# A Mamba block with a mixture of experts, fp32, 16 sequences: step sizes, B and C made token-wise in one product, Softplus in one activation, the loop written out, other places for every stage

**Profile.** How to read it: one execution, slowest core, us unless ns; L and a number is a source line. 1 busy time by engine, 2 the same in 40 slices (tenths; PEclk the granted TensorE clock), 3 DMA queues, 4 the chain that set the end, 5 groups by cost and what they waited for, 6 DMA issues and landing times.

```text
span 1485.6 us, 29999 instructions
## 1 busy us (share of the span) xinstructions
PE 1360.0 (92%) x9314; PEld 1246.4 (84%) x9314; DVE 1243.0 (84%) x1580; ACT 1214.3 (82%) x2087; POOL 1274.1 (86%) x657
## 2 busy tenths in 40 slices
PE   2599999989999899998999989998999989999998
PEld 2488998979899798987989889897898979889887
DVE  3398988988989798887988978898888977889896
ACT  3788888788887788887888877888888778887874
POOL 3689899888988889898898989989799887989996
PEclk8699999999999999999999999999999999999999
DMA  5733443433434343443433434443343433434342
GB/s 131 179 98 115 118 130 104 124 105 111 124 111 122 100 115 118 114 121 102 121 111 111 123 101 120 121 122 103 105 129 104 124 103 109 121 105 121 120 122 71
DMA packets 184577, 171.21 MB, mean 115 GB/s; under 512 B 42672, under 2 KB 167632, under 8 KB 184400
## 3 DMA queue, kind: packets, MB, share of 16 engines
q1 hardware_dynamic: 150608, 121.86, 28.3%
q10 hardware_dynamic: 33792, 47.20, 11.5%
HBM read 163.72 MB, written 5.24 MB: 114 GB/s over the span
## 4 chain that ended last, share of the span: by engine, by line
PE 48%; issue 16%; ACT 15%; POOL 13%; DVE 5%; ACTq 2%; DMA 1%; SPq 0%; DVEq 0%; POOLq 0%
PE pair_ps L868 21%; PE out_ps L987 11%; PE front_ps L868 7%; POOL state L472 7%; PE turn_ps L949 5%; ACT L562 4%; ACT decay L562 4%; PE out_ps L997 4%; POOL state L481 3%; POOL moe L487 2%; ACT L570 2%; DVE u L786 2%; ACT L628 1%; ACT moe L570 1%; ACTq L545 1%
## 5 line engine op out<-in xcount | busy, mean ns | idle before, releaser
L769 DVE TENSOR_TENSOR_SCAN state<-decay,state 128x512 f32<-128x512 f32 x512 | 613.2, 1213 | 111.8 <-ACT decay L562 88.6
L472 POOL TENSOR_TENSOR state<-du,b_rep 128x1024 f32<-128x1024 f32 x256 | 610.6, 2388 | 86.8 <-DVE u L786 86.6
L562 ACT ACTIVATE decay<-dt,neg_a 128x255 f32<-128x255 f32 x1024 | 440.1, 467 | 65.2 <-DVE state L769 57.1
L987 PE MATMUL out_ps<-w_down,moe 128*128 128x256 f32 x1536 | 359.5, 380 | 0.5 <-POOL moe L487 0.5
L987 PEld LDWEIGHTS out_ps<-w_down,moe 128*128 128x128 f32 x1536 | 282.8, 190 | 34.8 <-issue 0.7
L487 POOL TENSOR_TENSOR moe<-moe,rw_rep 128x512 f32<-128x512 f32 x192 | 261.7, 1363 | 49.1 <-DVE moe L793 32.3
L949 PE MATMUL turn_ps<-ident,state 128*128 128x128 f32 x1280 | 175.7, 278 | 72.4 <-DVE state L769 38.0
L868 PE MATMUL pair_ps<-xnT_hi,w_up_hi 128*128 128x256 f32 x768 | 231.3, 301 | 7.7 <-ACT moe L570 4.9
L868 PE MATMUL pair_ps<-xnT_hi,w_gate_hi 128*128 128x256 f32 x768 | 235.9, 307 | 1.2 <-DVE moe L793 1.1
L481 POOL TENSOR_TENSOR state<-state,c_rep 128x1024 f32<-128x1024 f32 x96 | 228.1, 2376 | 9.8 <-DVE state L769 8.5
L949 PEld LDWEIGHTS turn_ps<-ident,state 128*128 128x128 f32 x1280 | 144.5, 142 | 102.3 <-issue 54.1
(11 more groups left out here) (100 smaller groups left out, 2214.6 us busy)
## 6 DMA issues: line engine op xcount, KB each, us to landing
w_down<-in_L_ffn_w_down_dram SPq DMA_DIRECT2D x384, 128.0 KB, 2.5
b_rep<-b_dram ACTq DMA_DIRECT2D x128, 256.0 KB, 3.3
rw_rep<-rw_dram SPq DMA_DIRECT2D x256, 96.0 KB, 2.5
rw_rep<-rw_dram SPq DMA_DIRECT2D x256, 64.0 KB, 2.7
c_rep<-b_dram ACTq DMA_DIRECT2D x96, 128.0 KB, 3.0
rw_rep<-rw_dram SPq DMA_DIRECT2D x256, 32.0 KB, 2.4
x_in<-L_attn_input_states_dram SPq DMA_DIRECT2D x16, 256.0 KB, 3.8
res<-L_attn_input_states_dram SPq DMA_DIRECT2D x16, 256.0 KB, 3.8
```

Of the source, the lines that this page charges most:

```text
L472: pool.tensor_tensor(state[:, n % STATES, :, :], du2[:, q, :, :], b_rep[:, n // BCH % 2, n % BCH, :][:, None, :].broadcast_to([P, ET, T]), ...
L562: last = act.activation(decay[:, h, j, 1:T], dt[:, q, e, 1:T], ACT.Exp, scale=neg_a[:, e, n:n + 1])
L769: dve.tensor_tensor_scan(x, decay[:, h, :, :].rearrange("p e t -> p (e t)"), x, 0.0, ALU.mult, ALU.add).then_inc(scanned, 1)
L987: last = pe.matmul(out_ps[:, c, :], moe[:, p % RING, j, c * P:(c + 1) * P], w_down[:, p % RING, j, :], start=(p == 0 and j == 0 and c == 0 ...
```

**Starting point.**

| | before |
|---|---|
| median of three runs | 1488.14 us (1485.0 to 1488.45) |
| profiled execution | 1487.38 us, span 1485.6 us |
| TensorE busy, weight loads | 1360.0 us (92%), 1246.4 us |
| GpSimd busy | 1274.1 us (86%) |
| VectorE busy | 1243.0 us (84%) |
| ScalarE busy | 1214.3 us (82%) |
| DMA, mean | 115 GB/s |
| DMA of instructions, two queues | 1.39 and 0.75 MB |
| chain of waits by engine | TensorE 48%, issue 16%, ScalarE 15%, GpSimd 13%, VectorE 5% |
| granted TensorE clock | 0.98 of full speed |

**Reference program.**

```python
# x: (16, 256, 256); E = 512 channels, N = 16 states, R = 128, 32 experts of 96, top 8
xn = layernorm(x)
hidden, gate = split(einsum('blh,he->bel', xn, W_in))
hidden = silu(causal_depthwise_conv4(hidden) + conv_bias)
dt, Bm, Cm = split(einsum('ble,ed->bld', hidden^T, W_x), [R, R + N])      # 128 + 16 + 16 columns
dts = softplus(einsum('blr,re->ble', dt, W_dt) + b_dt)
dA  = exp(dts[..., None] * -exp(A_log));  dBu = dts * Bm * hidden
state = dA_t * state + dBu_t;  ys_t = sum_n state * C_t                  # scan over 256 tokens
mamba = ((ys + hidden * D) * silu(gate)) @ W_out
moe   = sum_e w_e * (silu(xn @ w_gate[e]) * (xn @ w_up[e])) @ w_down[e]  # w_e: softmax, top 8, normed
out   = x + mamba + moe
```

**Modification.**

`low`, `bcT` and `C` of a block become `low` and `lowT`. Before, 128 + 32 rows were made channel-wise in two sets of four products, and the C part turned back to tokens by a product with the identity. After, 160 columns are made token-wise in eight products, copied to `low_tok` and `c_tok`, and both turned channel-wise by four transposes. The softplus was max(x, 0) + ln(1 + exp(-|x|)) from Relu, Abs, Exp, Ln and an addition on GpSimd; it is one Identity with bias, then one Softplus. The loop of seven passes is written out on all engines, the GpSimd head goes through the same places as all, and the places change throughout.

```diff
-    FRONT = ["xnT", "hid0", "hid1", "logits", "weightsT", "low", "dt0", "dt1", "C"]
+    FRONT = ["xnT", "hid0", "hid1", "logits", "weightsT", "low", "lowT", "dt0", "dt1"]
...
-    UNIT_AT = [6, 6, 9, 21, 22, 31, 37, 42, 46, 51, 55, 55, 55, 70, 77, 81, 87, 92, 101, 102, 112, 115, 121, 121]
-    OUT_AT = [37, 37, 51, 59, 66, 88, 90, 101, 118, 123, 137, 139]
-    TURN_AT = [Q * (n + 1) + 1 for n in BY_TURN]
...
-    PE_FRONT = {'xnT': -109, 'hid0': -99, 'hid1': -92, 'logits': -87, 'weightsT': -63, 'low': -51, 'dt0': -41, 'dt1': -29, 'C': -25}
-    GATE_AT = (46, 55)
...
-    SILU_AT = [-1, 10, 25, 33, 48, 51, 61, 72, 92, 92, 112, 113]
-    SCALAR_FRONT = {'xnT': -115, 'hid0': -108, 'hid1': -99, 'weightsT': -68, 'low': -53, 'dt0': -42, 'dt1': -30, 'C': -9}
-    CONV_SILU_AT, ROUTER_EXP_AT, EXP_AT, SOFTPLUS_AT, FIRST_AT, SKIP_AT = (-68, -81, -30, -24, 7, 16)
-    GATE_SILU_AT = (51, 60)
...
-    ADD_AT = [Q * (n + 1) + 1 for n in BY_TURN]
-    ROW_ADD_AT = [Q * (n + 2) + 0 for n in BY_ROW]
...
-    ROW_MUL_AT = [Q * (n + 1) + -8 for n in BY_ROW]
-    RSTD_AT, TAP_SUM_AT, STEP_INPUT_AT, GATED_AT = (-125, -90, -22, 144)
+    UNIT_AT = [0, 2, 8, 24, 30, 33, 42, 44, 47, 55, 55, 56, 56, 61, 70, 84, 87, 102, 102, 107, 107, 112, 119, 119]
+    OUT_AT = [39, 41, 51, 57, 59, 92, 94, 105, 114, 125, 145, 146]
+    TURN_AT = [[9, 14], [19, 21], [32, 32], [48, 50], [69, 70], [81, 81], [99, 102], [109, 110], [119, 119], [126, 126]]
...
+    PE_FRONT = {'xnT': -109, 'hid0': -99, 'hid1': -94, 'logits': -85, 'weightsT': -66, 'low': -51, 'lowT': -47, 'dt0': -40, 'dt1': -26}
+    GATE_AT = [44, 56]
...
+    SILU_AT = [-2, 13, 24, 36, 44, 48, 63, 75, 92, 95, 112, 115]
+    SCALAR_FRONT = {'xnT': -115, 'hid0': -107, 'hid1': -99, 'weightsT': -64, 'low': -53, 'lowT': -50, 'dt0': -44, 'dt1': -32}
+    CONV_SILU_AT, ROUTER_EXP_AT, SOFTPLUS_AT, FIRST_AT, SKIP_AT = [-66, -86, -23, 4, 19]
+    GATE_SILU_AT = [46, 62]
...
+    ADD_AT = [[23, 27], [36, 37], [52, 59], [72, 74], [81, 93], [101, 109], [113, 116], [123, 126], [130, 132]]
+    ROW_ADD_AT = [32, 49, 68, 83, 102, 120]
...
+    ROW_MUL_AT = [19, 33, 54, 59, 83, 91]
+    RSTD_AT, TAP_SUM_AT, STEP_INPUT_AT, GATED_AT = [-125, -93, -18, 141]
...
-            main(0, 0, True, False)
-            with eng.Fori(0, (BLOCKS - 2) // 2) as g:
-                main(2 * g + 1, 1, False, False)
-                main(2 * g + 2, 0, False, False)
-            main(BLOCKS - 1, 1, False, True)
+            for i in range(BLOCKS):
+                main(i, i % 2, i == 0, i == BLOCKS - 1)
...
-                pool.wait_ge(soft_step, 2 * i + 2)
-                pool.tensor_tensor(dt[:, q, :, :], conv[:, q, :, :], tmp[:, q, :, :], ALU.add).then_inc(dt_ready, 1)
...
-                    act.activation(low[:, :], front_ps[:, 0, :], ACT.Copy)
+                    act.activation(low_tok[:, :, :], front_ps[:, :, 0:R], ACT.Copy)
+                    act.activation(c_tok[:, q, :, :], front_ps[:, :, R:R + 2 * NS], ACT.Copy).then_inc(front_read_a, 1)
+                elif name == "lowT":
+                    act.activation(low, front_ps[:, 0, :], ACT.Copy)
...
-                        act.activation(conv[:, q, e + j, :], front_ps[:, j, :], ACT.Relu, bias=b_dt[:, e + j:e + j + 1])
-                        last = act.activation(tmp[:, q, e + j, :], front_ps[:, j, :], ACT.Abs, bias=b_dt[:, e + j:e + j + 1])
+                        last = act.activation(conv[:, q, e + j, :], front_ps[:, j, :], ACT.Identity, bias=b_dt[:, e + j:e + j + 1])
...
-                act.activation(tmp[:, q, :, :], tmp[:, q, :, :], ACT.Exp, scale=-1.0).then_inc(soft_step, 1)
...
-                act.activation(tmp[:, q, :, :], tmp[:, q, :, :], ACT.Ln, bias=1.0).then_inc(soft_step, 1)
+                act.activation(dt[:, q, :, :], conv[:, q, :, :], ACT.Softplus).then_inc(dt_ready, 1)
...
-                    for e in range(ET):
-                        last = pe.matmul(front_ps[:, 0, :], w_x[:, e, 0:R], u2[:, q, e, :], start=(e == 0), stop=(e == ET - 1))
-                    for e in range(ET):
-                        last = pe.matmul(front_ps[0:2 * NS, 1, :], w_x[:, e, R:R + 2 * NS], u2[:, q, e, :],
-                                         start=(e == 0), stop=(e == ET - 1))
-                elif name == "C":
-                    pe.wait_ge(front_read_a, read_a(i, "dt1"))
                     for c in range(TT):
-                        last = pe.matmul(front_ps[:, 0, c * 2 * NS:(c + 1) * 2 * NS], bcT[:, c * P:(c + 1) * P],
-                                         ident[0:2 * NS, 0:2 * NS], start=True, stop=True)
+                        for e in range(ET):
+                            last = pe.matmul(front_ps[:, c, 0:R + 2 * NS], u2[:, q, e, c * P:(c + 1) * P], w_x[:, e, :],
+                                             start=(e == 0), stop=(e == ET - 1))
+                elif name == "lowT":
+                    pe.wait_ge(front_read_a, read_a(i, "low"))
+                    for c in range(TT):
+                        pe.transpose(front_ps[:, 0, c * P:(c + 1) * P], low_tok[:, c, :], ident[:, :])
+                        last = pe.transpose(front_ps[0:2 * NS, 1, c * P:(c + 1) * P], c_tok[:, q, c, :], ident[:, :])
```

More of the change, by code:

```diff
@@ L73, in build @@
     UNITS = [(2 * g + k % 2, k // 2) for g in range(PAIRS // 2) for k in range(4)]
-    UNIT_AT = [6, 6, 9, 21, 22, 31, 37, 42, 46, 51, 55, 55, 55, 70, 77, 81, 87, 92, 101, 102, 112, 115, 121, 121]
-    OUT_AT = [37, 37, 51, 59, 66, 88, 90, 101, 118, 123, 137, 139]
-    TURN_AT = [Q * (n + 1) + 1 for n in BY_TURN]
-    TURN_GAP = 0
-    TURN_Y_AT, PROJECT_AT = (135, 159)
-    PE_FRONT = {'xnT': -109, 'hid0': -99, 'hid1': -92, 'logits': -87, 'weightsT': -63, 'low': -51, 'dt0': -41, 'dt1': -29, 'C': -25}
@@ L80, in build @@
-    GATE_AT = (46, 55)
-    SILU_AT = [-1, 10, 25, 33, 48, 51, 61, 72, 92, 92, 112, 113]
-    SCALAR_FRONT = {'xnT': -115, 'hid0': -108, 'hid1': -99, 'weightsT': -68, 'low': -53, 'dt0': -42, 'dt1': -30, 'C': -9}
-    CONV_SILU_AT, ROUTER_EXP_AT, EXP_AT, SOFTPLUS_AT, FIRST_AT, SKIP_AT = (-68, -81, -30, -24, 7, 16)
-    GATE_SILU_AT = (51, 60)
-    MUL_AT = [14, 22, 38, 48, 58, 60, 80, 87, 106, 108, 121, 125]
-    ADD_AT = [Q * (n + 1) + 1 for n in BY_TURN]
-    ROW_ADD_AT = [Q * (n + 2) + 0 for n in BY_ROW]
@@ L92, in build @@
-    STATS_AT, NORMED_AT, LO_AT, LOGITS_AT, ROUTE_AT, TAPS0_AT, TAPS1_AT, SUM_AT, TOTAL_AT = (-123, -115, -112, -85, -67, -98, -92, 135, 159)
-    WEIGH_AT = [14, 18, 44, 49, 57, 59, 78, 87, 99, 109, 121, 133]
-    ROW_MUL_AT = [Q * (n + 1) + -8 for n in BY_ROW]
-    RSTD_AT, TAP_SUM_AT, STEP_INPUT_AT, GATED_AT = (-125, -90, -22, 144)
+    UNIT_AT = [0, 2, 8, 24, 30, 33, 42, 44, 47, 55, 55, 56, 56, 61, 70, 84, 87, 102, 102, 107, 107, 112, 119, 119]
+    OUT_AT = [39, 41, 51, 57, 59, 92, 94, 105, 114, 125, 145, 146]
@@ new lines, in build @@
+    TURN_AT = [[9, 14], [19, 21], [32, 32], [48, 50], [69, 70], [81, 81], [99, 102], [109, 110], [119, 119], [126, 126]]
+    TURN_Y_AT, PROJECT_AT = [132, 133], 159
+    PE_FRONT = {'xnT': -109, 'hid0': -99, 'hid1': -94, 'logits': -85, 'weightsT': -66, 'low': -51, 'lowT': -47, 'dt0': -40, 'dt1': -26}
+    GATE_AT = [44, 56]
+    SILU_AT = [-2, 13, 24, 36, 44, 48, 63, 75, 92, 95, 112, 115]
+    SCALAR_FRONT = {'xnT': -115, 'hid0': -107, 'hid1': -99, 'weightsT': -64, 'low': -53, 'lowT': -50, 'dt0': -44, 'dt1': -32}
@@ new lines, in build @@
+    CONV_SILU_AT, ROUTER_EXP_AT, SOFTPLUS_AT, FIRST_AT, SKIP_AT = [-66, -86, -23, 4, 19]
+    GATE_SILU_AT = [46, 62]
+    MUL_AT = [14, 29, 45, 49, 56, 63, 77, 89, 106, 110, 124, 129]
+    ADD_AT = [[23, 27], [36, 37], [52, 59], [72, 74], [81, 93], [101, 109], [113, 116], [123, 126], [130, 132]]
+    ROW_ADD_AT = [32, 49, 68, 83, 102, 120]
+    STATS_AT, NORMED_AT, LO_AT, LOGITS_AT, ROUTE_AT, TAPS0_AT, TAPS1_AT, TOTAL_AT = [-127, -115, -111, -84, -78, -98, -92, 159]
+    SUM_AT = [135, 135]
+    WEIGH_AT = [12, 31, 41, 47, 57, 57, 72, 90, 103, 108, 129, 131]
@@ L99, in pieces @@
+    ROW_MUL_AT = [19, 33, 54, 59, 83, 91]
+    RSTD_AT, TAP_SUM_AT, STEP_INPUT_AT, GATED_AT = [-125, -93, -18, 141]
+    SPLIT_VECTOR_AT = [-109, -101, -93, -90, -69, -46, -44, -37, -36]
+    SPLIT_SCALAR_AT = [-126, -113, -108, -106, -106, -96, -95, -68, -65, -60, -53, -46, -39, -39, -36, -26, -23, -20]
+    SPLIT_POOL_AT = [-107, -101, -101, -92, -69, -69, -32, -29, -18]
     def pieces(p):
@@ L150, in build @@
         rw = logit
-        low = sb("low", [P, T])
+        low_tok = sb("low_tok", [P, TT, R])
+        low = low_tok[:, :, :].rearrange("p t r -> p (t r)")
         rwT = low[0:X, :]
@@ L220, in build @@
         taps_done = sem("taps_done")
-        soft_step = sem("soft_step")
         dt_ready = sem("dt_ready")
@@ L266, in build @@
                                    src[g * es:(g + 1) * es, k * P:(k + 1) * P, :].rearrange("e p i -> p e i")))
-        PER_STEP = [2, 0, 2, 0, 2, 0, 2, 2, 2, 2, 0, 2, 2, 0, 0, 0]
-        SPLIT_AT = [range(sum(PER_STEP[:s]), sum(PER_STEP[:s + 1])) for s in range(NS)]
```

(62 more changed lines are left out.)

**After the run.** Change in run time: -6.1%.

| | before | after |
|---|---|---|
| median | 1486.57 us (4 runs) | 1395.97 us (4 runs, 1394.09 to 1397.99) |
| ratio after/before | | 0.9393, 95% interval 0.9369 to 0.9416 |
| span of the profiled execution | 1485.6 us | 1394.8 us |

The account below looks back on a forecast made before the run. Several limits at once, TensorE leading the chain with 48%; 16 blocks x 2.2 us = 35 us plus 3 us at the start, so 1488 - 38 = 1450 us, range 1416 to 1490 in 8 cases of 10.

Parts of the forecast that it names:

- The unrolled loop should neither cost nor give much: Loop of seven passes written out on all engines: claimed no cost and no gain of note, code coming by DMA already.
- the same product returns on it after 87.2 us: Chain of waits on TensorE: the distance between returns of one product, 87.2 us, read as the length of a block.
- I call it even: TensorE's work per block: eight products of 160 columns and four transposes replace eight of 256 and C's two, no net change.
- The functions at 38 us: Shorter softplus and new low product: 2.2 us in each of 16 blocks, 35 us, plus 3 us at the kernel's start.
- The places: New order of work in a block: ScalarE's Silu work split into one more group, two more table loads, 2.6 us per block.
- Only that part can shrink: About 30 us of a block where the chain leaves TensorE: gain at most TensorE's 6.7 us of idle time.
- The way to the other side: New places make in-order queues wait: two table loads and 1 us of waits per block uncovered, about 1504 us; slower 0.13.

**Why the prediction was wrong.**

The changed kernel took 1396.0 us for 1486.6, ratio 0.9393 (0.9369 to 0.9416), where 1450 us had been forecast in a range of 1416 to 1490. Faster was right; the size failed, because the largest single term, the loop, was set to zero.

**"The unrolled loop should neither cost nor give much: the code comes by DMA already" failed, and was the main miss.** Writing the loop out alone brought the kernel from 1486.1 to 1442.8 us, 43.3 of the 90.6 us: the loop is the largest cause. That code comes by DMA either way was true; what costs is, first, the jump back. In the kernel before, the compare-and-branch held TensorE's queue for 4.35 us at the median, 0.08 us where it wasn't taken, and behind theirs VectorE's queue was silent for 3.3 us and ScalarE's for 2.4 to 2.9. Second, in the loop the values of the waits are computed in registers (29999 instructions recorded for 26606), and the waits stand in other instructions. With one jump instead of six, and the registers kept in 12 of 14 blocks, the kernel took 1467.7 us; one block was 90.8 us long, at the jump, the others of the loop about 87.2, and blocks outside it about 85.9. From such lengths in the kernel before, six jumps cost 24.5 us, 4.1 each, and the registers 19.5 us, 1.5 in each block. Most of these 1.5 us is not the arithmetic: at the last Silu of each looped block ScalarE waited for TensorE in a register operation and then loaded its table (1.28 us); written out, it loaded the table first, and 0.97 us of the wait were still left behind it. That part is read from the traces and not tested by a run of its own. "Runtime: NRT & Kernel Launch", Instruction fetch mechanics, in the Trainium skill says that a taken branch out of the current pages forces a fetch of its target before work goes on. By this rule the loop would have been a term of its own, and the trace agrees, with 4.35 us on TensorE; on GpSimd the jump back over 190 recorded instructions (two blocks) took 0.2 us, over 558 (six blocks) 3.3. "Advanced Engine Details and Errata", Control Flow Timing, in the Trainium skill has about 108 ns for a compare-and-branch; the branches not taken took 0.04 to 0.09 us here, and the taken one on TensorE 4.35.

**The block length that the prediction read, "the same product returns on it after 87.2 us", lay between two products that had no jump between them.** Blocks alternated between 87.2 and 90.5 to 92.3 us. The length of one more block would have shown the jump before any run; the 1.5 us of the registers show in one distance alone, 85.9 us, from the block that was written out ahead of the loop.

**"On TensorE ... I call it even" failed.** The low product stood on TensorE from 736.37 to 740.03 us before, 3.66 us; its start and the next product's, by the timeline of TensorE (start, us):

```profile
736.37 1.89 PE L910 MATMUL front_ps<-u,w_x 128*128 128x256 f32 x8
738.19 1.91 PE L912 MATMUL front_ps<-u,w_x 128*32 128x256 f32 x8
740.03 1.09 PE L949 MATMUL turn_ps<-ident,state 128*128 128x128 f32 x8
```

After, with 160 columns, from 692.03 to 694.20 us, 2.17 us:

```profile
692.03 2.33 PE L894 MATMUL front_ps<-w_x,u 128*128 128x160 f32 x16
694.20 1.04 PE L931 MATMUL turn_ps<-ident,state 128*128 128x128 f32 x8
```

The four transposes cost about what the two products of C did. So by these starts TensorE has 1.5 us less in each block, 24 us in all. The set with 32 rows had cost as much as the one with 128 (1.84 and 1.82 us), and 160 columns for 256 took 2.17 us for 3.66: the time went by the columns streamed, not by the rows made.

**The functions at 38 us, 35 from the blocks and 3 from the start, were oversized where they acted alone.** With the loop written out and the old places they brought 18.9 us in all, about 1.0 us per block where 2.2 had been forecast; TensorE, with less work, was idle 29.5 us in 800 instead of 18.8. The first softplus ended 3 us sooner, as forecast, but the next block then followed another 4.1 us sooner; how much of that comes from the new head on GpSimd, which this run kept, stays open.

**The places were priced only by their two more table loads, and given no gain of their own; that failed too.** The loads came as counted, 32 more, and ScalarE's busy time came out even as forecast (1214.3 and 1215.1 us). But the order of work gave more than the loads took: on top of loop and functions the new places took 1423.9 to 1396.0 us, 27.9 us, TensorE's idle time from 29.5 to 15 us in 800. They fit only these functions: under the old ones, with the loop written out, the new places took 1448.1 us where the old ones took 1442.8; and with the old softplus alone put back at the new places the kernel took 1428.5 us, 32.5 us more, where both functions together had brought 18.9 at the old places. With the old low product alone put back it took 1431.3 us, 35 us more, of which an unlucky place for its turned-back C is a part. So the 90 us part into 43.3 for the loop, 18.9 for the functions and 27.9 for the places behind them in this order only (the three add up because they are steps of one row of runs); with the places ahead of the functions they would be 5 us lost and 52 won. Which of the many places matter wasn't tried.

**"Only that part can shrink: at most the 6.7 us in which TensorE is idle" held in its number, by luck, and failed in its reason.** 90.6 / 16 = 5.7 us per block were got. But TensorE's work shrank as well: over the whole kernel it was busy 1319.1 us for 1360.0, 41 us less, and only the other 50 us were idle time. (A few of the 41 us are the start: in the first 200 us the granted clock was 0.90 before and 0.96 after.)

**The way to the other side did not come, and its sum was short:** it named two more table loads and 1 us of new waits in each block, but 1504 us holds the 16 x 1 us alone. The loads came, 32 of 1.28 us, and the kernel still became faster.

**What to carry to other kernels.**

In a loop on the chip, look at the loop's own line on each engine's queue and lay the lengths of several blocks side by side: what alternates with the pass is the jump (4.1 us here), and what sets looped blocks off from written-out ones is the waits on computed values (1.5 us here). Look there for a table load that starts only when the wait ahead of it ends. Such a program is better written out where its length allows. A saving gives its full worth only when the order of work is fitted to it: the same two functions brought 18.9 us at the old places and 52 us at the new ones.

**What the runs showed of the hardware.**

- A taken jump back over two blocks of code took 3.96 to 4.46 us on TensorE's queue; about 3.3 on VectorE's, 2.4 to 2.9 on ScalarE's, 0.2 on GpSimd's. The kernel lost 4.1 us by each. GpSimd's is short only for a short body: over two blocks it has 190 recorded instructions, over six, 558, and there its jump took 3.3 us as well.
- A table load on ScalarE runs ahead of the wait of its activation where that wait is on the activation itself (0.97 us of waiting were left behind the load), and behind it where the wait is a register operation of its own (2.46 us of idle time, then the 1.28 us load).
- With only the loop written out, the kernel moved no more code: 1.21 and 0.48 MB on the two instruction queues, for 1.39 and 0.75 before.
- Softplus as one activation took 1.06 us on 128x1024, as Exp and Ln did, and its table load 1.283 us like every other.
- An fp32 product of 256 columns took as long with 32 rows of output as with 128 (the set of four 1.84 and 1.82 us).
